# Moving one layer's value projection, half of its queries and its ones column to other steps of a software pipeline

## The chip, the cores and the metric

One core of one Trainium2 chip. The metric is the device time of one execution of the whole program in microseconds (us), as a median over several runs. Engines: PE (TensorE, matmuls and transposes; PEld is its loading of weights), DVE (VectorE), ACT (ScalarE), POOL (GpSimd), SP (SyncE, which here only issues DMAs). The engines run their own instruction streams in order and meet at semaphores.

## The reference, cut to what matters

Sixteen sequences (256 rows, 256 features, 16 heads of 16) go through two blocks, which the kernel treats as three layers of attention and a feed-forward:

```
# first block
z  = mha(x, x, Wq1, Wk1, Wv1, mask0, causal=True)          # layer 0
x1 = layernorm(x + z, ln1)
z  = mha(x1, context, Wq2, Wk2, Wv2, mask1, causal=False)  # layer 1
x2 = layernorm(x1 + z, ln2)
z  = relu(x2 @ fc1.T + b1) * mask0                         # feed-forward
x3 = layernorm(x2 + (z @ fc2.T + b2) * mask0, ln3)
# second block
q, k, v = x3 @ Wq.T + bq, ctx @ Wk.T + bk, ctx @ Wv.T + bv # layer 2
attn = softmax(where(key_mask, q k.T / sqrt(16), -inf))
out  = layernorm(x3 + (attn v) @ Wo.T + bo)
```

Layer 2's keys and values come from the context alone, its queries from x3, the output of the feed-forward.

## The kernel before

**Units and slots.** One sequence in one layer is a unit; there are 48. They are ordered in four groups of four sequences: four units of layer 0, four of layer 1, four of layer 2, then the next group. A unit's work is spread over several slots, and each slot has 16 steps, one for each head. In slot s, step n, each engine first does the maxima of unit s - 1, head n; from step 4 on the scores of unit s - 2, head n - 4 (steps 0 to 3: the last four heads of unit s - 3); then the value products of four heads where a group of four is complete (steps 9, 13, 1, and `last_values` in step 5); and then the tasks that the table `TASKS` lists for that step. An entry `("v_a", 0, (2,))` says: task v_a for unit s - 0, if that unit is of layer 2. There are 51 slots. Every engine runs through the same table and does its own part of each task, so the table is the order of five instruction streams at once: moving an entry moves it on every engine that has a part in it. The slots in which the new unit is of layer 2 are 8 to 11, 20 to 23, 32 to 35 and 44 to 47.

**The tasks that matter here.** PE's parts stand in lines 592 to 763, ACT's in 787 to 860, DVE's in 906 to 1040, POOL's in 443 to 497.

- maxima (PE L657 to L663, DVE L957, L960): products of queries and keys into one of two banks `mb`, and their row maxima. PE may write a bank only when DVE has reduced what lay there two products before (L653).
- scores (PE L689 to L695, ACT L824): the products again, with the maxima taken off, into one of two banks `eb`; ACT takes the exponentials.
- values (PE L711), take_o (ACT L829), o_T (PE L721: eight transposes, four for each half, o_T0 and o_T1, each into a bank of its own), divide (DVE L975 reciprocals, L978 z): the attention's output.
- q_a, q_b (PE L592 to L603): the two halves of the queries. After q_b ACT takes them (L805 in layer 2), POOL makes their low part (L447, `low_part`: what the rounding to 16 bits left out), and SP sends high and low part into the tile `stack`, from which maxima and scores read (L351 to L376). In layer 2 SP sends the keys first, then the queries, then the key bias. k_a, k_b: the keys, likewise.
- v_a, v_b (PE L620 to L627, twelve matmuls), take_v (DVE L946 in layer 2): values into the tile `vt`.
- key_on (DVE L936, L938): the ones column of `vt`, 1 where the key is not masked: a comparison on 128 x 2 elements and a copy to 128 x 32.
- keep_T (PE L642, DVE L929): the same column for layers 0 and 1.
- residual (DVE L988, L1013), norm (DVE L996, L999, L1001, which writes `var_eps`; POOL L465, the root), scaled (DVE L1026, which writes xn; POOL L477 and L484, gain and bias; after layer 1 also L481 and L487). ffn_norm and ffn_scaled are the same for the feed-forward's layer norm.
- x_T and ffn_T (PE L583, ACT L835): four transposes of xn, for the next layer's queries and the feed-forward. fc1 and fc2 (PE L548) are the feed-forward's products.
- q_a of layer 2 waits until ACT has taken ffn_T's transposes out of their bank (L599).

**Banks.** All projections, transposes and small products share three PSUM banks `pj`, given out in turn in the order in which the tasks stand in the table (lines 157 to 179). A job waits until the job three before it has been read:

```
self.jobs[u, name] = Job(n % BANKS, self.by_bank[n % BANKS])
...
if job.turn:
    pe.wait_ge(pj_free[job.bank], job.turn)
```

In slots 21 and 22 the jobs come, before the change, as max_T, fc2, k, ffn_T, o_T0, o_T1, q, v, x_T, fc1.

**Lines of a step.** DVE and PE both go through step 6 of a layer-2 slot like this: maxima, scores, ffn_T, o_T and divide; through steps 8 to 12: maxima and scores, norm (step 8), v_a (9), v_b, take_v and scaled (10), x_T (12).

Of the kernel before, what the change touches and what calls it, by code (L numbers as in the profile page):

```python
# [72 lines left out]
ANY = (0, 1, 2)  # L73

TASKS = {
    0: [("max_T", 2, ANY), ("keep_T", 1, (1,)), ("fc2_a", 4, (1,)), ("q_a", 0, (0,)), ("row_mask", 4, (0,))],
    1: [("take_v", 1, (0,)), ("fc2_b", 4, (1,)), ("mask0", 1, (0,)), ("ffn_residual", 4, (1,))],
    2: [("k_a", 0, (2,)), ("mask_row", 4, (0,)), ("q_a", 0, (1,))],
    3: [("ffn_norm", 4, (1,)), ("k_b", 0, (2,)), ("q_b", 0, (0,))],
    4: [("q_b", 0, (1,)), ("q0", 0, (1,)), ("ffn_scaled", 4, (1,))],  # L80
    5: [("last_values", 3, ANY), ("key_on", 0, (2,)), ("q0", 0, (0,)), ("take_o1", 3, ANY), ("k_a", 0, (1,))],
    6: [("ffn_T", 4, (1,)), ("o_T", 3, ANY), ("divide", 3, ANY), ("split_x", -1, (0,)), ("k_a", 0, (0,))],
    7: [("residual", 3, (1,)), ("k_b", 0, (1,)), ("q_a", 0, (2,)), ("q_b", 0, (2,)), ("k_b", 0, (0,)),
        ("residual", 3, (0,))],
    8: [("z_T", 3, (2,)), ("norm", 3, (0, 1))],
    9: [("v_a", 0, (2,)), ("e0", 0, (1,))],
    10: [("v_b", 0, (2,)), ("wo_a", 3, (2,)), ("take_v", 0, (2,)), ("scaled", 3, (1,)), ("wo_b", 3, (2,)),
        ("v_a", 0, (1,)), ("scaled", 3, (0,)), ("v_b", 0, (1,)), ("residual", 3, (2,))],
    11: [("take_v", 0, (1,)), ("e0", 0, (0,)), ("count", 0, (0, 1))],
    12: [("x_T", 3, (1,))],  # L90
    13: [("norm", 3, (2,)), ("keep_T", 0, (0,)), ("take_o0", 2, ANY), ("split_context", 2, (0,)),
        ("x_T", 3, (0,))],
    14: [("v_a", 0, (0,)), ("fc1_a", 3, (1,)), ("fc1_b", 3, (1,))],
    15: [("v_b", 0, (0,)), ("scaled", 3, (2,))],
}
# [1034 lines left out]
```

## Time and profile before

| what | value |
|---|---|
| median of 3 runs | 1136.61 us (1135.19 to 1137.93) |
| the profiled execution: its own time | 1139.87 us |
| the profiled execution: span from first to last instruction | 1137.6 us |
| busy: PE, DVE, ACT, POOL | 1034.0, 834.6, 697.4, 440.4 us |
| mean granted clock of TensorE | 0.973 |

The page gives each engine's busy time, the chain that ended last (followed back from the last instruction, at each step to what released it), and groups of instructions by line. The timeline gives instructions in order of time with the start, the duration, and in brackets how long the engine sat idle before them and who released it. Adjacent instructions of the same line stand in one row with their count. Matmuls overlap: a row's duration reaches to the end of its last matmul, and the next row can start before it.

### The profile page before, as it was taken

To read this page: it belongs to the slowest core of one execution; us is meant where nothing else is said; L and a number is where in the kernel's file an instruction comes from. 1 tells how busy PE (TensorE), PEld (TensorE's weight loads), DVE (VectorE), ACT (ScalarE), POOL (GpSimd) and SP (SyncE) were. 2 spreads that over 40 slices of the span, in tenths; PEclk is the share of its full clock that TensorE was granted. 3 is DMA by queue.
4 is the path that set the end of the run, shared out by engine and by line. 5 is a ranking of instruction groups with operands and counts; after the bars stand their busy time and mean duration, and the time that the engine had idled before them with its cause. 6 is when DMAs were issued, how large, how long until landed. Compare 5 with 4: busy or idle time off the path is not lost.

```text
span 1137.6 us, 26218 instructions
## 1 busy us (share of the span) xinstructions
PE 1034.0 (91%) x10112; PEld 757.1 (67%) x10112; DVE 834.6 (73%) x1891; ACT 697.4 (61%) x1400; POOL 440.4 (39%) x379
## 2 busy tenths in 40 slices
PE   5699999998999999989999999999899999998985
PEld 3477766666778766666677776666678876665642
DVE  7567787677777887776877778677777787777662
ACT  2356666666656676666665667656666666666562
POOL 5124444334233444443333444333423343444222
PEclk7799999999999999999999999999999999999997
DMA  6753332234444423233345333223443432323200
GB/s 137 182 88 56 63 61 39 39 48 85 85 76 90 72 39 58 39 57 53 75 95 101 58 66 50 39 39 48 85 86 77 95 67 39 57 46 51 38 20 19
DMA packets 82362, 74.43 MB, mean 65 GB/s; under 512 B 11664, under 2 KB 82112, under 8 KB 82112
## 3 DMA queue, kind: packets, MB, share of 16 engines
q1 hardware_dynamic: 82240, 72.77, 35.6%
q8 instruction: 81, 1.33, 0.6%
q14 instruction: 41, 0.34, 0.1%
HBM read 17.54 MB, written 4.20 MB: 19 GB/s over the span
## 4 chain that ended last, share of the span: by engine, by line
PE 56%; DVE 23%; DVEq 6%; ACT 4%; issue 4%; DMA 3%; POOL 1%; SPq 1%; ACTq 1%; POOLq 0%
PE pj L548 14%; PE po L711 11%; DVE rowmax L960 10%; PE pj L556 7%; DVEq L891 5%; PE mb L663 5%; PE eb L695 4%; PE pj L721 3%; DVE xn L1026 2%; DMA stack<-len_bias 2%; DVE y L988 2%; PE eb L689 2%; PE mb L659 2%; DVE stats L996 2%; ACT probs L824 2%
## 5 line engine op out<-in xcount | busy, mean ns | idle before, releaser
L824 ACT ACTIVATE probs<-eb 128x512 f32<-128x512 f32 (+1 forms) x768 | 417.8, 564 | 299.3 <-PE eb L695 164.6
L960 DVE TENSOR_REDUCE rowmax<-mb 128x2 f16<-128x512 f32 x512 | 339.7, 693 | 101.6 <-PE mb L663 89.7
L663 PE MATMUL mb<-stack 65*128 65x256 f16 x1024 | 198.5, 275 | 20.1 <-DVE rowmax L960 14.6
L695 PE MATMUL eb<-stack 66*128 66x256 f16 x1024 | 196.4, 273 | 4.4 <-ACT probs L824 1.4
L447 POOL TENSOR_TENSOR hl<-qk,hl 128x512 f16<-128x512 f32 x96 | 113.7, 1184 | 216.4 <-ACTq L808 216.2
L711 PE MATMUL po<-probs,vt 128*32 128x256 f32 x3072 | 194.9, 372 | 1.0 <-ACT probs L824 1.0
L957 DVE TENSOR_REDUCE blockmax<-mb 128x3 f16<-128x384 f32 x256 | 138.4, 556 | 49.6 <-PE mb L660 42.5
L465 POOL TENSOR_TENSOR rstd<-var_eps,minus_half 128x2 f32<-128x2 f32 x64 | 44.9, 702 | 288.8 <-DVE var_eps L1001 288.8
L663 PEld LDWEIGHTS mb<-stack 65*128 65x128 f16 x1024 | 86.8, 98 | 87.3 <-DVE rowmax L960 50.5
L711 PEld LDWEIGHTS po<-probs,vt 128*32 128x32 f32 x3072 | 80.8, 109 | 68.7 <-issue 28.3
L695 PEld LDWEIGHTS eb<-stack 66*128 66x128 f16 x1024 | 94.9, 98 | 26.2 <-ACT probs L824 12.6
L548 PE MATMUL pj<-xT,w_sb 128*128 128x256 f32 x384 | 98.8, 394 | 0.0
L477 POOL TENSOR_TENSOR x<-xn,rows_sb 128x512 f32<-128x512 f32 x48 | 61.0, 1272 | 51.8 <-DVEq L1030 51.8
L548 PEld LDWEIGHTS pj<-xT,w_sb 128*128 128x128 f32 x384 | 70.5, 197 | 10.1
L689 PE MATMUL eb<-stack 66*128 66x256 f16 x256 | 70.4, 275 | 5.4 <-DMA stack<-negmax 4.0
L657 PE MATMUL mb<-stack 65*128 65x128 f16 x256 | 58.0, 226 | 15.8 <-DMA stack<-len_bias 8.3
L659 PE MATMUL mb<-stack 65*128 65x256 f16 x256 | 71.6, 280 | 0.0
L829 ACT COPY oT<-po 128x512 f32<-128x512 f32 x96 | 56.5, 588 | 19.2 <-PE po L711 19.2
L1026 DVE TENSOR_SCALAR xn<-y,meanvar,rstd 128x256 f32<-128x256 f32 x128 | 60.0, 510 | 6.0 <-POOL rstd L465 6.0
L556 PE MATMUL pj<-x_hl,w_hl 128*128 128x256 f16 x384 | 57.2, 291 | 7.4 <-DVE w_hl L1057 7.4
L484 POOL TENSOR_TENSOR x<-x,rows_sb 128x512 f32<-128x512 f32 x48 | 61.0, 1271 | 7.1 <-issue 0.4
L494 POOL TENSOR_TENSOR ctxm<-ctx_hl,mrow 128x1024 f16<-128x1024 f16 x16 | 34.2, 2138 | 70.2 <-ACTq L842 70.2
(111 smaller groups left out, 1852.1 us busy)
## 6 DMA issues: line engine op xcount, KB each, us to landing
stack<-hl SPq DMA_DIRECT2D x384, 128.0 KB, 4.1
stage<-in_xT SPq DMA_DIRECT2D x16, 256.0 KB, 3.7
x<-in_x SPq DMA_DIRECT2D x16, 256.0 KB, 2.8
stage<-in_ctxT SPq DMA_DIRECT2D x16, 256.0 KB, 3.3
out_y<-xn SPq DMA_DIRECT2D x16, 256.0 KB, 2.2
rows_sb<-in_rows SPq DMA_DIRECT2D x1, 1408.0 KB, 9.2
w_sb<-in_weights SPq DMA_DIRECT2D x1, 1280.0 KB, 13.3
stack<-negmax SPq DMA_DIRECT2D x48, 8.0 KB, 1.8
```

The lines of the kernel that those rows point to most:

```text
L447: pool.tensor_tensor(hl[u % 2][:, side, 1], qk[u % 2][:, side], hl[u % 2][:, side, 0], ALU.subtract).then_inc(lo_ready, 1)
L548: mm = pe.matmul(dst, lhs(k), rhs(k), start=(k == 0), stop=(k == KT - 1))
L556: mm = pe.matmul(dst, lhs(a, k), rhs(b, k), start=(n == 0), stop=(n == len(order_of_parts) - 1))
L659: pe.matmul(dst[:, P:3 * P], st[rws, 0, h, P:SEQ], st[rws, 1, h, :], start=True, stop=False)
L663: mm = pe.matmul(dst[:, t * SEQ:(t + 1) * SEQ], st[rws, 0, h, t * P:(t + 1) * P], st[rws, 1, h, :], start=True, stop=True)
L689: pe.matmul(dst[:, 0:SEQ], st[:, 1, h, 0:P], st[:, 0, h, :], start=True, stop=False)
L695: mm = pe.matmul(dst[:, t * SEQ:(t + 1) * SEQ], st[:, 1, h, t * P:(t + 1) * P], st[:, 0, h, :], start=True, stop=True)
L711: mm = pe.matmul(po[VW * j:VW * (j + 1), g % 2, lo:SEQ], vt[u % VTILES][:, t, HG * g + j, :], pr[:, j, t * SEQ:t * SEQ + SEQ - lo], start= ...
L824: act.activation(probs[g % 2][:, h % HG, 0:cols_used], eb[n % 2][:, 0:cols_used], ACT.Exp, scale=SCALE).then_inc(probs_ready, 1)
L957: dve.tensor_reduce(blocks[:, h, :], src[:, 0:3 * P].rearrange("p (b t) -> p b t", b=3), AX_X, ALU.max).then_inc(mb_free, 1)
L960: dve.tensor_reduce(most[:, :, h], src[:].rearrange("p (t k) -> p t k", t=ST), AX_X, ALU.max).then_inc(mb_free, 1)
L1026: a = dve.tensor_scalar(xn[:, t, :], y[:, t, :], meanvar[:, t, 0:1], rstd[:, t:t + 1], ALU.subtract, ALU.mult)
```

## The change

Only the table changes. In layer 2, v_a, v_b and take_v go from steps 9 and 10 to step 6, ahead of ffn_T; q_b goes from step 7 to step 8, ahead of the norm; key_on goes from step 5 to step 11. In layer 1, keep_T goes from step 0 of the following slot to its step 1. In layer 0, q_a goes from step 0 to the end of step 1. In step 13 and in step 1 two neighbours change places.

```diff
 TASKS = {
-    0: [("max_T", 2, ANY), ("keep_T", 1, (1,)), ("fc2_a", 4, (1,)), ("q_a", 0, (0,)), ("row_mask", 4, (0,))],
-    1: [("take_v", 1, (0,)), ("fc2_b", 4, (1,)), ("mask0", 1, (0,)), ("ffn_residual", 4, (1,))],
+    0: [("max_T", 2, ANY), ("fc2_a", 4, (1,)), ("row_mask", 4, (0,))],
+    1: [("mask0", 1, (0,)), ("take_v", 1, (0,)), ("keep_T", 1, (1,)), ("fc2_b", 4, (1,)),
+        ("ffn_residual", 4, (1,)), ("q_a", 0, (0,))],
...
-    5: [("last_values", 3, ANY), ("key_on", 0, (2,)), ("q0", 0, (0,)), ("take_o1", 3, ANY), ("k_a", 0, (1,))],
-    6: [("ffn_T", 4, (1,)), ("o_T", 3, ANY), ("divide", 3, ANY), ("split_x", -1, (0,)), ("k_a", 0, (0,))],
-    7: [("residual", 3, (1,)), ("k_b", 0, (1,)), ("q_a", 0, (2,)), ("q_b", 0, (2,)), ("k_b", 0, (0,)),
+    5: [("last_values", 3, ANY), ("q0", 0, (0,)), ("take_o1", 3, ANY), ("k_a", 0, (1,))],
+    6: [("v_a", 0, (2,)), ("v_b", 0, (2,)), ("take_v", 0, (2,)), ("ffn_T", 4, (1,)), ("o_T", 3, ANY),
+        ("divide", 3, ANY), ("split_x", -1, (0,)), ("k_a", 0, (0,))],
+    7: [("residual", 3, (1,)), ("k_b", 0, (1,)), ("q_a", 0, (2,)), ("k_b", 0, (0,)),
         ("residual", 3, (0,))],
-    8: [("z_T", 3, (2,)), ("norm", 3, (0, 1))],
-    9: [("v_a", 0, (2,)), ("e0", 0, (1,))],
-    10: [("v_b", 0, (2,)), ("wo_a", 3, (2,)), ("take_v", 0, (2,)), ("scaled", 3, (1,)), ("wo_b", 3, (2,)),
+    8: [("q_b", 0, (2,)), ("z_T", 3, (2,)), ("norm", 3, (0, 1))],
+    9: [("e0", 0, (1,))],
+    10: [("wo_a", 3, (2,)), ("scaled", 3, (1,)), ("wo_b", 3, (2,)),
         ("v_a", 0, (1,)), ("scaled", 3, (0,)), ("v_b", 0, (1,)), ("residual", 3, (2,))],
-    11: [("take_v", 0, (1,)), ("e0", 0, (0,)), ("count", 0, (0, 1))],
+    11: [("take_v", 0, (1,)), ("e0", 0, (0,)), ("count", 0, (0, 1)), ("key_on", 0, (2,))],
     12: [("x_T", 3, (1,))],
-    13: [("norm", 3, (2,)), ("keep_T", 0, (0,)), ("take_o0", 2, ANY), ("split_context", 2, (0,)),
-        ("x_T", 3, (0,))],
+    13: [("norm", 3, (2,)), ("split_context", 2, (0,)), ("keep_T", 0, (0,)), ("take_o0", 2, ANY), ("x_T", 3, (0,))],
...
 }
```

## Rows read from the trace of the kernel before

**Rows 1.** The page, chain that ended last: shares of the span by engine.

```profile
PE 56%; DVE 23%; DVEq 6%; ACT 4%; issue 4%; DMA 3%; POOL 1%; SPq 1%; ACTq 1%; POOLq 0%
```

**Rows 2.** Timeline of slot 20, PE: start, duration, engine, out<-in, [idle before].

```profile
451.95 0.66 PE L583 MATMUL pj<-ident,xn 128*128 128x128 f32 x4 [0.94 <-DVE xn L1026]
452.44 1.04 PE L721 MATMUL pj<-ident,oT 128*128 128x128 f32 x8
...
453.81 1.97 PE L548 MATMUL pj<-xT,w_sb 128*128 128x256 f32 x8
...
457.66 0.83 PE L556 MATMUL pj<-w_hl,ctx_hl 128*128 128x256 f16 x6
458.33 0.38 PE L663 MATMUL mb<-stack 65*128 65x256 f16 x2
...
458.77 0.82 PE L556 MATMUL pj<-w_hl,ctx_hl 128*128 128x256 f16 x6
...
461.41 0.66 PE L583 MATMUL pj<-ident,xn 128*128 128x128 f32 x4 [0.69 <-DVE xn L1026]
462.25 0.39 PE L663 MATMUL mb<-stack 65*128 65x256 f16 x2 [0.18 <-DVE rowmax L960]
...
466.41 0.38 PE L663 MATMUL mb<-stack 65*128 65x256 f16 x2
```

**Rows 3.** Timeline of slot 20, DVE.

```profile
452.03 0.70 DVE L960 TENSOR_REDUCE rowmax<-mb 128x2 f16<-128x512 f32 x1
452.63 0.68 DVE L936 TENSOR_SCALAR key_on<-key_i 128x2 f32<-128x2 int32 x1
453.39 0.20 DVE L938 COPY vt<-key_on 128x32 f32<-128x32 f32 x1
453.48 0.69 DVE L960 TENSOR_REDUCE rowmax<-mb 128x2 f16<-128x512 f32 x1
...
454.51 0.76 DVE L978 TENSOR_TENSOR z<-pj,rden 128x256 f32<-128x256 f32 x2
...
458.69 0.17 DVE L1001 TENSOR_SCALAR var_eps<-meanvar 128x2 f32<-128x2 f32 x1
...
459.97 0.75 DVE L946 SCALAR_TENSOR_TENSOR vt<-pj,rows_sb 128x256 f32<-128x256 f32 x2
460.63 0.73 DVE L1026 TENSOR_SCALAR xn<-y,meanvar,rstd 128x256 f32<-128x256 f32 x2
```

**Rows 4.** Timeline of slot 24, PE.

```profile
550.38 1.09 PE L721 MATMUL pj<-ident,oT 128*128 128x128 f32 x8 [0.56 <-ACT oT L829]
```

**Rows 5.** Timeline of slot 24, DVE.

```profile
551.84 0.76 DVE L978 TENSOR_TENSOR z<-pj,rden 128x256 f32<-128x256 f32 x2
```

**Rows 6.** Timeline at the start of slot 24, PE: m_0, behind slot 23.

```profile
542.86 0.38 PE L663 MATMUL mb<-stack 65*128 65x256 f16 x2 [0.69 <-DVE rowmax L960]
```

**Rows 7.** Timeline of slot 20, POOL.

```profile
453.43 1.27 POOL L484 TENSOR_TENSOR x<-x,rows_sb 128x512 f32<-128x512 f32 x1
457.49 1.16 POOL L447 TENSOR_TENSOR hl<-qk,hl 128x512 f16<-128x512 f32 x1 [2.79 <-ACTq L808]
459.00 0.70 POOL L465 TENSOR_TENSOR rstd<-var_eps,minus_half 128x2 f32<-128x2 f32 x1 [0.36 <-DVE var_eps L1001]
...
462.71 1.04 POOL L481 TENSOR_TENSOR ffn_bias<-rows_sb,mask 128x512 f32<-128x512 f32 x1
```

**Rows 8.** Timeline of slot 33, POOL.

```profile
754.26 1.16 POOL L447 TENSOR_TENSOR hl<-qk,hl 128x512 f16<-128x512 f32 x1 [4.33 <-ACTq L808]
```

**Rows 9.** Timeline of slot 33, DVE.

```profile
754.74 0.70 DVE L1001 TENSOR_SCALAR var_eps<-meanvar 128x2 f32<-128x2 f32 x1
```

**Rows 10.** Timeline of slot 20, SP (DMA issues).

```profile
460.05 0.61 SPq L376 DMA_DIRECT2D stack<-key_bias  x1
```

**Rows 11.** DMA issues of the whole run: KB each, median us to landing.

```profile
stack<-key_bias SPq DMA_DIRECT2D x16, 8.0 KB, 3.9
```

**Rows 12.** Stretch 512.6-516: us, busy of PE, PEld, DVE, ACT, POOL, granted clock, DMA.

```profile
512.60:516.00 3.40, 3.40 (x24) 1.82 (x23) 1.36 (x3) 1.88 (x4) 3.12 (x4) 0.52 0.32 60
```

## The prediction

> **What bounds the kernel now.** I read the chain that ended last first: most of it is TensorE, a quarter VectorE [rows 1]. So the work hops between the two, and a moved instruction counts only where its engine holds the chain. Then I read the timelines of the four engines over one layer-2 slot, since nearly all of the diff lies there. Layer-2 slots are 8 to 11, 20 to 23, 32 to 35 and 44 to 47, sixteen of the 51; the one shown is slot 20. I call m_n and s_n the products for maxima and for scores that step n issues.
>
> What to see: between steps 5 and 13 TensorE has gaps and VectorE has none. PE idles 0.94 us in front of the feed-forward's transposes at 451.95 and 0.69 us in front of those of x at 461.41, both times for an xn that VectorE has only just written, and m_13 at 462.25 waits for VectorE's maxima of step 11 [rows 2]. VectorE runs from m_5 at 452.03 to the scaled xn at 460.63 without a gap [rows 3]. From 462.25 to the next slot's step 5 PE issues back to back. The slot is therefore one chain: VectorE from m_5 to the maxima of step 11, then PE. Three slots of every four are like this (twelve, call them A); the fourth of a group (11, 23, 35, 47, call them B) has no layer norm in step 8.
>
> **Values from steps 9 and 10 to step 6.** Twelve matmuls, 0.67 us per six (457.66 to 458.33) [rows 2], 1.34 us in all. At their old place they lie beside VectorE's chain, so taking them out of steps 9 and 10 frees PE and shortens nothing. At the new place they start at 451.01 at the latest (451.95 less 0.94), end at 452.35, and fill the first gap. The transposes of the feed-forward then start 0.4 us late, which delays nothing by itself, since VectorE is not back for them before 453. Price on PE: zero both ways, covered by VectorE's chain; without that cover the gain would be at most 1.34 us a slot.
>
> **take_v on VectorE, and a bank.** It costs 0.66 us of VectorE (459.97 to 460.63) [rows 3] at either place, so moving it within the chain is neutral. But the projection banks go round in threes in task order: max_T, fc2, k, v, then ffn_T, o_T0, o_T1, so that the second half of o_T now takes the bank of v and must wait until take_v has read it. The new times: m_5 452.03; with key_on gone m_6 at 452.63; take_v 0.60 later at 453.23, its last result 0.75 on, at 453.98. PE follows 0.05 later (xn ends at 461.36, PE starts at 461.41 [rows 2, 3]), so o_T1 starts at 454.03. In slot 24, where VectorE waits for o_T, z starts 1.46 after the first of the eight transposes (550.38 to 551.84) [rows 4, 5], so 1.02 after the fifth, as four take some 0.44 (a bit under half of 1.04 [rows 2]): here at 455.05. Before it was 454.51 [rows 3]. Without the bank it would be 454.32 (less key_on's 0.85, plus 0.66), so the wait costs 0.73, and VectorE is 0.54 late although key_on has left the front.
>
> **key_on from step 5 to step 11.** It took 0.85 us of the chain (452.63 to 453.48) [rows 3], most of it blocked: its first instruction lasts 0.68 us on two elements. That 0.85 is in the times above. Behind the maxima of step 11 it delays only those of step 12, which PE needs two steps later, behind m_13, s_13 and sixteen value matmuls; I cost it at nothing in A. The cover is thin: these take about 1.5 us, and key_on and the maxima of step 12 nearly as much. In B there is no such cover: there m_0 of the next slot waits 0.69 us on VectorE [rows 6], and the 0.34 us of an unblocked key_on goes through: 0.17 for a tiny operation such as var_eps, 0.08 to the copy, 0.09 from there [rows 3]. 4 x 0.34, less what PE saves there: take 1.2 us; bounds 0 and 4 x 0.85.
>
> **The second half of the queries to step 8.** Before, PE reached q at 453.81 and POOL's low part of q began at 457.49 and ended at 458.65, just ahead of var_eps at 458.69 [rows 2, 3, 7]. From o_T's start to q were 1.37 us (452.44 to 453.81). Now q's first half starts behind o_T1: 454.03 + 1.37 less 0.44 = 454.96, 1.15 late; m_8 and s_8 then come between its halves, 0.44 us (458.33 to 458.77). So the low part begins near 457.49 + 1.59 = 459.08 and ends 1.16 later, at 460.24. var_eps is due at 458.69 + 0.54 = 459.23, inside it. Slot 33 shows what then happens: a low part of 754.26 to 755.42 and a var_eps from 754.74 to 755.44, four times as long as the 0.17 of slot 20 [rows 3, 8, 9]. Behind var_eps stand m_9 and m_10, behind these the scaled xn: POOL's queue holds the root behind the low part as well. From the end of var_eps to take_v are 1.11 us, for m_9 and m_10 (458.86 to 459.97 [rows 3]). var_eps now ends 0.02 behind the low part, as in slot 33, at 460.26 instead of 459.40, 0.86 late; take_v being gone, xn starts 1.11 later, at 461.37 instead of 460.63: -0.85 + 0.73 + 0.86 = +0.74 us, and m_13 with it. If the low part came after var_eps, the root would still wait for it: 460.4 + 0.70 for the root = 461.1, +0.5. I take +0.7 in A, between 0.5 and 0.74: 12 x 0.7 = 8.4 us.
>
> SP: the four transfers of q's rows go last before the key bias, issued at 460.05 and landing 3.9 us later, at 463.95 [rows 10, 11]; m_0 of the next slot comes at 466.41 [rows 2]. Moved by 1.6 us it lands at 465.6: cost nothing, 1.5 us of cover left in A, about 1 in B.
>
> **What moves at no price.** keep_T of layer 1 and q_a of layer 0 go from step 0 to step 1 on a PE that issues them back to back either way; their readers come two steps later or more. The rest of the diff changes the order of tasks on different engines. Bounds: -0.1 to +0.1 us in 32 slots.
>
> **The clock.** The granted clock stands at 1.2 instead of 2.4 GHz after 512.6 [rows 12]: 3.4 us at 0.52, so some 1.6 us lost. There are five such falls in the slots, four right behind the waits of steps 11 to 13 in A, one behind step 6. The change takes 1.34 us of PE work out of steps 9 and 10 and fills step 6: PE idles longest just where most falls begin. Not shown how many more: bounded by -5 and +7 (all twelve A slots); I take eight in A and none at step 6, three more in all, 3 x 1.6 = 4.9 us.
>
> **Sum**: 8.4 + 1.2 + 4.9 = +14.5 us on the profiled execution's 1139.9 (span 1137.6 and 2.3 around it), which lies 3.3 above the median of 1136.6; so 1151.1.
>
> **Rivals.**
> First, *faster*: key_on's 0.85 leaves the chain and stays out. It decides at the sum of the two new waits: the forecast has 0.73 at the bank and 0.86 at var_eps; below 0.85 together the slot gets shorter, and where both are hidden the gain is 12 x 0.85 = 10.2, less 1.2 for B: 1127.6. For it: key_on's share of VectorE's chain is in the rows, and nothing in the trace before shows o_T waiting for a bank. Against: the bank follows from the order of tasks, and the low part is moved by PE's own program. Chance 0.15.
> Second, *no net change*: only one of the two waits comes, and the clock falls as often as before: -0.85 + 0.73 or 0.86, 0.1 us a slot or less, 1136.6 within 2.3. Chance 0.12.
> Third, *much slower through key_on*: at step 11 POOL runs two operations of the layer norm back to back, the second from 462.71 for 1.04 us [rows 7]. If key_on's copy is held through that one, the maxima of step 12 come 0.9 us later, PE waits 0.8 at m_14, 12 x 0.8 = 9.6 on top: 1160.7. The row speaks against it: the copy ran at 453.39 in 0.20 us while POOL's operation from 453.43 took its usual 1.27 [rows 3, 7]; neither held the other. Chance 0.13. The Trainium skill has the rule that would make it so: its page "SBUF — State Buffer" (SBUF: two separate sides) says that an fp32 copy from SBUF to SBUF runs in a mode that locks out GpSimd and is locked out by it; by it the sum is this rival's.
>
> **Numbers.** Forecast 0.60 (1142 to 1160), rivals 0.15, 0.12, 0.13. The range 1136 to 1163 holds the forecast, the third rival and half of the second. A measurement of this kernel tells 0.2%, 2.3 us, from no change: faster 0.15, same 0.12, slower 0.73.
>
> **What would show it.** In the changed profile's A slots: o_T1 starting some 0.06 behind take_v with PE idle about a microsecond before it; var_eps lasting 0.8 to 1.2 us under POOL's low part; A slots of 25.6 us where the clock holds; key_on at step 11 ending with POOL's first operation. I am wrong if o_T runs through, if var_eps takes 0.17, or if A slots get shorter.

## The result and the profile after

The changed kernel takes **1168.2 us** (median of 6 runs, 1163.46 to 1172.34) against 1135.9 for the kernel before (6 runs), a ratio of 1.0288 (95% interval 1.0251 to 1.0325). It is slower, as forecast, but by 32.3 us in place of 14.5, and lies above the range.

The profiled execution of the changed kernel took 1163.46 us (span 1161.3, mean granted clock 0.956). Line numbers are those of before plus one. On its page, first the busy times, then the chain that ended last ([rows 1] before), then two of the costliest groups of instructions:

```profile
PE 1050.6 (90%) x10112; PEld 766.0 (66%) x10112; DVE 851.4 (73%) x1891; ACT 697.0 (60%) x1400; POOL 439.8 (38%) x379
...
PE 59%; DVE 23%; DVEq 5%; DMA 4%; issue 3%; ACT 3%; POOL 1%; SPq 1%; ACTq 1%; POOLq 0%
...
L664 PE MATMUL mb<-stack 65*128 65x256 f16 x1024 | 201.9, 279 | 38.8 <-DVE rowmax L961 34.6
...
L722 PE MATMUL pj<-ident,oT 128*128 128x128 f32 x384 | 54.5, 278 | 18.0 <-DVE vt L947 13.3
```

The same 10112 matmuls are busy for 16.6 us longer (1034.0 before): there is no more work, but the mean granted clock is lower (0.956 against 0.973). L722, o_T, now waits 13.3 us for take_v, a wait that the kernel before does not have. L664, the products for maxima, waits 34.6 us for VectorE's maxima (14.6 before).

Where does it happen? Slot lengths, from one max_T (the first transposes of a slot on PE) to the next, added up by kind of slot, in us:

| slots | before | after | difference |
|---|---|---|---|
| A (12) | 307.7 | 330.6 | +22.9 |
| B (4) | 98.8 | 100.3 | +1.5 |
| layers 0 and 1 (31) | 652.3 | 652.3 | 0.0 |

So it is nearly all in A. Slot 9 of the changed kernel begins at 199.95 and has its clock at 2.4 GHz throughout. Timeline, PE:

```profile
208.58 1.48 PE L557 MATMUL pj<-w_hl,ctx_hl 128*128 128x256 f16 x12
209.89 0.60 PE L584 MATMUL pj<-ident,xn 128*128 128x128 f32 x4
210.33 0.60 PE L722 MATMUL pj<-ident,oT 128*128 128x128 f32 x4
211.71 0.66 PE L722 MATMUL pj<-ident,oT 128*128 128x128 f32 x4 [0.78 <-DVE vt L947]
...
218.52 0.39 PE L664 MATMUL mb<-stack 65*128 65x256 f16 x2 [1.56 <-DVE rowmax L961]
...
219.76 0.66 PE L584 MATMUL pj<-ident,xn 128*128 128x128 f32 x4
220.59 0.39 PE L664 MATMUL mb<-stack 65*128 65x256 f16 x2 [0.18 <-DVE rowmax L961]
...
221.13 1.07 PE L712 MATMUL po<-probs,vt 128*32 128x256 f32 x16
222.79 0.39 PE L664 MATMUL mb<-stack 65*128 65x256 f16 x2 [0.58 <-DVE rowmax L961]
```

Timeline of the same slot, DVE:

```profile
210.91 0.75 DVE L947 SCALAR_TENSOR_TENSOR vt<-pj,rows_sb 128x256 f32<-128x256 f32 x2
...
212.73 0.76 DVE L979 TENSOR_TENSOR z<-pj,rden 128x256 f32<-128x256 f32 x2
...
216.91 0.96 DVE L1002 TENSOR_SCALAR var_eps<-meanvar 128x2 f32<-128x2 f32 x1
...
218.98 0.72 DVE L1027 TENSOR_SCALAR xn<-y,meanvar,rstd 128x256 f32<-128x256 f32 x2
219.84 0.70 DVE L961 TENSOR_REDUCE rowmax<-mb 128x2 f16<-128x512 f32 x1
220.45 0.68 DVE L937 TENSOR_SCALAR key_on<-key_i 128x2 f32<-128x2 int32 x1
221.19 0.95 DVE L939 COPY vt<-key_on 128x32 f32<-128x32 f32 x1
222.05 1.28 DVE L961 TENSOR_REDUCE rowmax<-mb 128x2 f16<-128x512 f32 x2
```

And POOL:

```profile
216.69 1.15 POOL L448 TENSOR_TENSOR hl<-qk,hl 128x512 f16<-128x512 f32 x1 [4.30 <-ACTq L809]
217.94 0.70 POOL L466 TENSOR_TENSOR rstd<-var_eps,minus_half 128x2 f32<-128x2 f32 x1
219.83 1.27 POOL L478 TENSOR_TENSOR x<-xn,rows_sb 128x512 f32<-128x512 f32 x1 [1.19 <-DVEq L1031]
221.06 1.04 POOL L482 TENSOR_TENSOR ffn_bias<-rows_sb,mask 128x512 f32<-128x512 f32 x1
```

Three delays are to be seen. **The bank**: the values fill the gap that was there in front of the feed-forward's transposes; o_T1 then starts at 211.71, 0.05 behind the end of take_v (210.91 + 0.75), after 0.78 us of idleness. **var_eps**: 0.96 us in place of the 0.17 of [rows 3], ending 0.03 behind POOL's low part (216.69 + 1.15 = 217.84). Together they bring m_13 to 220.59 - 199.95 = 20.64 us after the slot's start. In slot 21 of the kernel before, which begins with the first of these two PE rows, m_13 is the second, and 487.19 - 467.15 = 20.04:

```profile
467.15 0.28 PE L675 MATMUL pj<-ident,rowmax 128*128 128x128 f16 x2
...
487.19 0.39 PE L663 MATMUL mb<-stack 65*128 65x256 f16 x2 [0.18 <-DVE rowmax L960]
```

**key_on**: its comparison ends with POOL's first operation (221.13 and 221.10), and its copy, 0.20 us in [rows 3], takes 0.95 and ends at 222.14, just behind POOL's second (222.10). The maxima of step 12 follow at 222.05, and PE has run out of work: it idles 0.58 us at m_14.

The clock, by stretches of slot 21 (us, then busy of PE, PEld, DVE, ACT, POOL, granted clock, DMA):

```profile
490.80:494.80 4.00, 2.50 (x20) 1.44 (x24) 3.79 (x8) 2.60 (x6) 2.72 (x4) 1.00 0.80 127
494.80:498.40 3.60, 3.60 (x23) 2.01 (x24) 2.81 (x4) 1.92 (x4) 3.32 (x3) 0.53 0.09 11
```

TensorE was busy for 2.50 of 4.00 us, behind it the clock stands at 1.2 GHz. Read through the whole run in this way, the changed kernel has such falls in all A slots but one, in five of them two in a row. That makes 16 stretches of some 3.4 us in A, and one more in slot 36 (layer 0), against 5 before ([rows 12] shows one).

### The profile page after: what moved, and what is told of

The parts are those of the page before. It is cut to its first block, busy times and chain, and to the rows that moved or that the text cites. A ratio compares the mean times of both kernels' runs of the same rounds, so it can differ in the third digit from the quotient of the medians.

```text
span 1161.3 us, 26218 instructions
## 1 busy us (share of the span) xinstructions
PE 1050.6 (90%) x10112; PEld 766.0 (66%) x10112; DVE 851.4 (73%) x1891; ACT 697.0 (60%) x1400; POOL 439.8 (38%) x379
## 4 chain that ended last, share of the span: by engine, by line
PE 59%; DVE 23%; DVEq 5%; DMA 4%; issue 3%; ACT 3%; POOL 1%; SPq 1%; ACTq 1%; POOLq 0%
PE pj L549 14%; PE po L712 11%; DVE rowmax L961 9%; PE pj L557 7%; PE mb L664 6%; PE eb L696 5%; DVEq L892 5%; PE pj L722 4%; DMA stack<-len_bias 2%; DVE y L989 2%; DVE xn L1027 2%; PE mb L660 2%; PE eb L690 2%; PE pj L584 2%; DVE stats L997 2%
## 5 line engine op out<-in xcount | busy, mean ns | idle before, releaser
L664 PE MATMUL mb<-stack 65*128 65x256 f16 x1024 | 201.9, 279 | 38.8 <-DVE rowmax L961 34.6
L696 PE MATMUL eb<-stack 66*128 66x256 f16 x1024 | 200.6, 278 | 4.5 <-ACT probs L825 1.4
L712 PE MATMUL po<-probs,vt 128*32 128x256 f32 x3072 | 201.7, 382 | 1.0 <-ACT probs L825 1.0
L664 PEld LDWEIGHTS mb<-stack 65*128 65x128 f16 x1024 | 88.1, 99 | 109.8 <-DVE rowmax L961 72.6
L549 PE MATMUL pj<-xT,w_sb 128*128 128x256 f32 x384 | 102.6, 398 | 0.0
L690 PE MATMUL eb<-stack 66*128 66x256 f16 x256 | 70.4, 275 | 3.6 <-DMA stack<-negmax 3.6
L660 PE MATMUL mb<-stack 65*128 65x256 f16 x256 | 71.5, 279 | 0.0
L722 PE MATMUL pj<-ident,oT 128*128 128x128 f32 x384 | 54.5, 278 | 18.0 <-DVE vt L947 13.3
```

The source lines that it names most:

```text
L549: mm = pe.matmul(dst, lhs(k), rhs(k), start=(k == 0), stop=(k == KT - 1))
L660: pe.matmul(dst[:, P:3 * P], st[rws, 0, h, P:SEQ], st[rws, 1, h, :], start=True, stop=False)
L664: mm = pe.matmul(dst[:, t * SEQ:(t + 1) * SEQ], st[rws, 0, h, t * P:(t + 1) * P], st[rws, 1, h, :], start=True, stop=True)
L690: pe.matmul(dst[:, 0:SEQ], st[:, 1, h, 0:P], st[:, 0, h, :], start=True, stop=False)
L696: mm = pe.matmul(dst[:, t * SEQ:(t + 1) * SEQ], st[:, 1, h, t * P:(t + 1) * P], st[:, 0, h, :], start=True, stop=True)
L712: mm = pe.matmul(po[VW * j:VW * (j + 1), g % 2, lo:SEQ], vt[u % VTILES][:, t, HG * g + j, :], pr[:, j, t * SEQ:t * SEQ + SEQ - lo], start= ...
```

## The experiments

Slot lengths are those of slots without a fall of the clock. The kernel before was measured again beside each group of kernels (1135.4 to 1137.5).

**1. Four parts, each alone on the kernel before.** First the values:

```diff
+    6: [("v_a", 0, (2,)), ("v_b", 0, (2,)), ("take_v", 0, (2,)), ("ffn_T", 4, (1,)), ...
-    9: [("v_a", 0, (2,)), ("e0", 0, (1,))],
-    10: [("v_b", 0, (2,)), ("wo_a", 3, (2,)), ("take_v", 0, (2,)), ...
+    9: [("e0", 0, (1,))],
+    10: [("wo_a", 3, (2,)), ...
```

> The kernel before with v_a, v_b and take_v of layer 2 moved to step 6, nothing else. Theory (bank): key_on still stands in front, so take_v ends near 454.8 in slot 20's clock and the second half of o_T starts 0.05 behind it; PE idles 1.5 to 1.8 us there, var_eps again falls under POOL's low part, A slots grow by about 1.2 us without any clock fall: 1150 to 1160 us with the clock. Rival (the clock alone makes the loss): o_T runs through, A slots without a fall keep 24.9 us, and only the number of falls grows. Rival (key_on's move alone makes the loss): no change, 1136 within 3.

Measured: 1163.98 us, ratio 1.0253 (1.0224 to 1.0283), A 25.95 to 26.13, B 25.66 and 25.72. Timeline of slot 9, PE, then DVE:

```profile
211.11 0.66 PE L721 MATMUL pj<-ident,oT 128*128 128x128 f32 x4 [1.62 <-DVE vt L946]
```

```profile
208.86 0.68 DVE L936 TENSOR_SCALAR key_on<-key_i 128x2 f32<-128x2 int32 x1
...
210.31 0.75 DVE L946 SCALAR_TENSOR_TENSOR vt<-pj,rows_sb 128x256 f32<-128x256 f32 x2
```

With key_on still in front of take_v the wait for the bank is 1.62 us, 0.84 more than in the changed kernel: key_on's 0.85 is indeed what the change takes out of that chain. The mechanism is the theory's. The time lies 4 us above its range; the clock fell in 12 stretches of layer 2's slots.

Then key_on alone:

```diff
-    5: [("last_values", 3, ANY), ("key_on", 0, (2,)), ...
+    5: [("last_values", 3, ANY), ...
-    11: [..., ("count", 0, (0, 1))],
+    11: [..., ("count", 0, (0, 1)), ("key_on", 0, (2,))],
```

> The kernel before with key_on moved from step 5 to step 11, nothing else. Theory (its copy is held by POOL's second operation): xn of step 10 and m_13 come 0.85 us earlier, but the copy lasts 0.9 instead of 0.2 us, m_14 waits 0.5 to 0.7 us, A slots change by -0.3 to 0, B slots by +0.3: 1136 within 4. Rival (the copy is free, as the prediction had it): A slots 0.8 us shorter, 1127 within 3.

Measured: 1142.11 us, ratio 1.0050 (1.0030 to 1.0071), A 25.32 to 25.53 (25.70 in slot 33): 0.45 longer, where it should have been up to 0.3 shorter. The expectation missed in slot length and in time (1136 within 4). Slot 21, DVE, then POOL:

```profile
488.70 0.68 DVE L936 TENSOR_SCALAR key_on<-key_i 128x2 f32<-128x2 int32 x1
489.45 0.95 DVE L938 COPY vt<-key_on 128x32 f32<-128x32 f32 x1
```

```profile
488.09 1.27 POOL L477 TENSOR_TENSOR x<-xn,rows_sb 128x512 f32<-128x512 f32 x1 [1.78 <-DVEq L1030]
489.31 1.04 POOL L481 TENSOR_TENSOR ffn_bias<-rows_sb,mask 128x512 f32<-128x512 f32 x1
```

The copy is held to the end of POOL's second operation (489.31 + 1.04 = 490.35; the copy ends at 490.40) without the rest of the change. What was gained in front was small: var_eps came under the low part (0.65 us in slot 21), and xn was only 0.2 us earlier.

The second half of the queries alone:

```diff
-    7: [..., ("q_a", 0, (2,)), ("q_b", 0, (2,)), ("k_b", 0, (0,)),
+    7: [..., ("q_a", 0, (2,)), ("k_b", 0, (0,)),
-    8: [("z_T", 3, (2,)), ...
+    8: [("q_b", 0, (2,)), ("z_T", 3, (2,)), ...
```

> The kernel before with q_b of layer 2 moved from step 7 to step 8, nothing else. Theory (the low part gets in the way of var_eps): the low part starts 0.44 us later, near 457.9 in slot 20's clock, var_eps lasts 0.4 to 0.5 us, A slots grow by 0.2 to 0.4 us: 1138 to 1143. Rival (only together with the bank wait does it cost anything): var_eps stays at 0.17 us, 1136 within 2.

Measured: 1139.34 us, ratio 1.0039 (1.0015 to 1.0063), A 25.11 to 25.31 (+0.25), B 24.72 as before; var_eps in slot 21 takes 0.41 us in place of 0.17. And what is left of the diff, in steps 0, 1 and 13:

> The kernel before with only the moves in layers 0 and 1 and the changed order of neighbours (keep_T and q_a from step 0 to step 1, steps 1 and 13). Theory: nothing on the path, 1136 within 2. Rival: these 32 slots lose some of the time, more than 3 us slower.

Measured: 1135.16 us, ratio 0.9984 (0.9964 to 1.0004): nothing.

**2. The clock in the changed kernel.** Twelve matmuls into the bank that x's transposes take next, in step 10, where PE waits 1.56 us for m_11:

```diff
-    10: [("wo_a", 3, (2,)), ...
+    10: [("fill", 3, (1,)), ("wo_a", 3, (2,)), ...
+                def fill(u):
+                    if layer_of(u + 3) < 2:
+                        return
+                    dst = bank(u, "x_T")
+                    for t in range(ST):
+                        split_rows_by_feature(dst, ctx_hl[seq_of(u)], WV3, t)
```

> The changed kernel with twelve more matmuls on PE at the end of step 10 in the A slots, into the bank that x's transposes overwrite; nothing reads them. Theory (half of the loss is the clock): they fit in the 1.56 us that PE waits there, A slots without a fall stay at 26.2 us, the sixteen stretches of 3.4 us at 1.2 GHz become at most five, and the time drops by 8 to 14 us against the changed kernel, to 1154 to 1160. Rival (the clock costs nothing that the waits do not hide): the falls go, the time stays at 1168 within 3. Rival (PE is the bound there): 12 to 16 us slower.

Measured: 1149.39 us, ratio to before 1.0118 (1.0100 to 1.0137), so 18.8 us less than the changed kernel (1168.2) with more work in it, and more than the 8 to 14 expected (the two profiled executions differ by 14.4). A slots are 26.2 to 26.3 with one of 26.6, as the undisturbed one of the changed kernel, B 25.1, and none of them has a fall. The stretches of slot 21 that answer to those above:

```profile
488.40:492.40 4.00, 3.53 (x31) 2.12 (x29) 3.83 (x7) 2.59 (x6) 2.72 (x4) 1.00 0.79 126
492.40:496.00 3.60, 3.01 (x29) 2.14 (x29) 2.73 (x4) 1.98 (x4) 3.31 (x3) 1.00 0.08 8
```

PE is busy for 3.53 us in place of 2.50, and the clock stays at 2.4 GHz. The wait at m_14 is as it was:

```profile
494.03 0.39 PE L664 MATMUL mb<-stack 65*128 65x256 f16 x2 [0.59 <-DVE rowmax L969]
```

**3. key_on elsewhere in the changed kernel.** First in step 2, then, as that had a price of its own, in step 1, where VectorE idles 0.92 and 1.58 us around m_1:

```diff
-    11: [..., ("count", 0, (0, 1)), ("key_on", 0, (2,))],
+    11: [..., ("count", 0, (0, 1))],
-    2: [("k_a", 0, (2,)), ...
+    2: [("key_on", 0, (2,)), ("k_a", 0, (2,)), ...
```

> The changed kernel with key_on in step 2 instead of step 11, where VectorE waits for PE. Theory (the copy held behind POOL's second operation): the 0.58 us before m_14 go, A slots without a fall 25.6 instead of 26.2, B slots 24.7 instead of 25.1: 7 to 9 us faster than the changed kernel, 1159 to 1161, more if falls go too. Rival (m_14 waits for the maxima for another reason): A slots stay at 26.2.

Measured: 1159.15 us, ratio 1.0206 (1.0189 to 1.0222), A 25.94 and 26.01. The wait at m_14 is gone, but at step 2 key_on stands in the feed-forward's chain on VectorE and costs 0.33 us there.

```diff
-    1: [("mask0", 1, (0,)), ("take_v", 1, (0,)), ("keep_T", 1, (1,)), ...
+    1: [("mask0", 1, (0,)), ("take_v", 1, (0,)), ("key_on", 0, (2,)), ("keep_T", 1, (1,)), ...
-    11: [..., ("count", 0, (0, 1)), ("key_on", 0, (2,))],
+    11: [..., ("count", 0, (0, 1))],
```

> The changed kernel with key_on in step 1 in place of step 11. It is the change with key_on really at no price, as the prediction had costed it. Theory (the wait at m_14 is key_on's copy held behind GpSimd's second operation, and nothing else): TensorE waits for nothing at m_14, A slots without a fall 25.5 to 25.6, B 24.7 to 24.8, so 16.7 us of chain shrink to 8 or 9; with the clock still falling in most A slots about 1150 to 1156. Rival, that the copy is not what held m_14: A 26.2 as in the changed kernel, about 1165.

Measured: 1156.47 us, ratio 1.0182 (1.0151 to 1.0213), A 25.53 and 25.68 in the two A slots without a fall, B 24.70 to 24.77. Slot 10 begins at 226.87; PE:

```profile
247.51 0.39 PE L664 MATMUL mb<-stack 65*128 65x256 f16 x2 [0.18 <-DVE rowmax L961]
247.74 0.38 PE L696 MATMUL eb<-stack 66*128 66x256 f16 x2
248.05 1.07 PE L712 MATMUL po<-probs,vt 128*32 128x256 f32 x16
249.05 0.39 PE L664 MATMUL mb<-stack 65*128 65x256 f16 x2
```

m_13 comes at 20.64, exactly as in the changed kernel, and m_14 waits for nothing. A slots are 25.6 long, the length forecast for the change. The time is a little above the theory's 1150 to 1156: there are 14 stretches at 1.2 GHz in the other ten A slots, and 0.5 us is less than the interval.

**4. The values one step earlier in the changed kernel**, at the end of step 5, so that take_v stands in front of m_6's maxima:

```diff
-        ... ("take_o1", 3, ANY), ("k_a", 0, (1,))],
-    6: [("v_a", 0, (2,)), ("v_b", 0, (2,)), ("take_v", 0, (2,)), ("ffn_T", 4, (1,)), ...
+        ... ("take_o1", 3, ANY), ("k_a", 0, (1,)),
+        ("v_a", 0, (2,)), ("v_b", 0, (2,)), ("take_v", 0, (2,))],
+    6: [("ffn_T", 4, (1,)), ...
```

> The changed kernel with v_a, v_b and take_v at the end of step 5 instead of in front of step 6's tasks, so that VectorE reads the bank before the maxima of step 6. Theory (the bank): o_T's second half waits at most 0.3 instead of 0.78 us, everything behind it comes 0.4 to 0.65 us earlier, A slots without a fall 25.5 to 25.8: 5 to 10 us faster than the changed kernel. Rival (the wait is only the other side of the order of tasks, VectorE being the bound): z no earlier, 1168 within 3.

Measured: 1156.14 us, ratio 1.0180 (1.0158 to 1.0202). The wait for the bank halves, as PE's line of slot 9 shows (0.78 above), and xn is 0.5 us earlier; B slots are 0.6 shorter. The clock now falls in every A slot, 19 stretches in all. The kernel is 12.1 us faster than the changed one in the medians, more than the 5 to 10 expected; the two profiled executions differ by 3.2 only (1160.24 against 1163.46). The chain accounts for 12 x 0.5 + 4 x 0.6 = 8.4 of it, and where the rest comes from stays open.

```profile
211.84 0.66 PE L723 MATMUL pj<-ident,oT 128*128 128x128 f32 x4 [0.39 <-DVE vt L948]
```

**5. Versions of the kernel before.** key_on to step 2 and take_v to step 14, both out of the chain from m_5 to xn:

```diff
-    5: [("last_values", 3, ANY), ("key_on", 0, (2,)), ...
+    5: [("last_values", 3, ANY), ...
-    2: [("k_a", 0, (2,)), ...
+    2: [("key_on", 0, (2,)), ("k_a", 0, (2,)), ...
-    10: [..., ("wo_a", 3, (2,)), ("take_v", 0, (2,)), ...
+    10: [..., ("wo_a", 3, (2,)), ...
-    14: [("v_a", 0, (0,)), ...
+    14: [("take_v", 0, (2,)), ("v_a", 0, (0,)), ...
```

> The kernel before with key_on of layer 2 in step 2 and take_v of layer 2 in step 14, where VectorE waits for PE; the projections stay where they were. Theory (A slots are VectorE's chain): key_on gives 0.2 us, as var_eps then falls under the low part, take_v 0.66: A slots 24.0 to 24.2 without a fall, 10 us from them, fewer falls: 1118 to 1127. Rival (PE bounds the slots): 1136 within 4.

Measured: 1140.33 us, ratio 1.0053 (1.0029 to 1.0077): the expectation missed. 1.5 us of VectorE's work left the chain of A, but the slots became only 0.5 shorter (24.33 to 24.66): key_on cost 0.33 at step 2, and var_eps fell under the low part (0.65 us). B became 1.0 longer, probably because take_v at step 14 has no cover there; that was not tried by itself. In the profiled execution three falls also came in the slots right behind B (24, 36 and 48), which were 1.5 to 1.6 us longer than before.

Then what the others had shown, on the kernel before: key_on at step 1; six unread matmuls (one t in place of ST) in front of x_T in step 12, where PE idles 0.69 us; and both.

```diff
-    1: [("take_v", 1, (0,)), ("fc2_b", 4, (1,)), ...
+    1: [("take_v", 1, (0,)), ("key_on", 0, (2,)), ("fc2_b", 4, (1,)), ...
-    5: [("last_values", 3, ANY), ("key_on", 0, (2,)), ...
+    5: [("last_values", 3, ANY), ...
```

> The kernel before with key_on moved alone, from step 5 to step 1 in front of the feed-forward's residual, where VectorE idles 0.93 and 1.58 us in slot 20. Theory, that the 0.85 us of key_on leaves the chain but that var_eps then comes while GpSimd makes the low part and is held (as with key_on at step 11, where xn came only 0.2 earlier): A slots 24.6 to 24.8, B the same or 0.3 shorter, 1131 to 1135. Rival, that the whole 0.85 is gained: A 24.05, about 1126. Rival, that key_on at step 1 costs what it cost at step 2 (0.33 in front of the feed-forward's residual): no gain, 1136 or more.

```diff
-    12: [("x_T", 3, (1,))],
+    12: [("fill", 3, (1,)), ("x_T", 3, (1,))],
```

> The kernel before with six more matmuls in the twelve A slots, in step 12 in front of x's transposes, where TensorE idles 0.69 us waiting for xn (nothing reads what they write). Theory that a good part of the time hangs on the granted clock falling behind those waits: the chain is as before (A 24.9), the four falls behind the waits of steps 11 to 13 go, each 1.6 us, so about 1130 (4 x 1.6 below 1136). Rival, that the clock falls anyway, somewhere else, or that the extra matmuls hold x's transposes up: 1135 to 1142, with A slots of 25 or more, or the same number of falls at other steps.

> Both of the two before: key_on in step 1, and six unread matmuls in front of x's transposes in the A slots. If the two effects are separate the gains add: 1125 to 1129. If the fill only moves the falls, as b_key1.

Measured: key_on at step 1 **1131.31 us**, ratio 0.9954 (0.9937 to 0.9971), faster than both kernels; the fill alone 1133.7, 0.9983 (0.9964 to 1.0002); both 1130.4, 0.9947 (0.9925 to 0.9969). Slot 21 of the first, DVE, then POOL:

```profile
466.35 0.16 DVE L936 TENSOR_SCALAR key_on<-key_i 128x2 f32<-128x2 int32 x1
466.58 0.20 DVE L938 COPY vt<-key_on 128x32 f32<-128x32 f32 x1
...
481.56 0.70 DVE L1001 TENSOR_SCALAR var_eps<-meanvar 128x2 f32<-128x2 f32 x1
```

```profile
481.08 1.15 POOL L447 TENSOR_TENSOR hl<-qk,hl 128x512 f16<-128x512 f32 x1 [4.33 <-ACTq L808]
482.40 0.70 POOL L465 TENSOR_TENSOR rstd<-var_eps,minus_half 128x2 f32<-128x2 f32 x1 [0.17 <-DVE var_eps L1001]
```

Where POOL is idle, key_on's comparison takes 0.16 us and its copy 0.20. The 0.85 us taken out of the chain comes back for the most part at var_eps, now 0.70: A is 0.2 shorter (24.66 to 24.86). The fill left 2 falls of 5 in the profiled execution, and with key_on at step 1 none between the first 57 us and the last 7; but over the runs a gain from the fill alone cannot be told from none, nor the two together from key_on alone. On the kernel before, the forecast of 1130 for the fill was too good.

## Why the prediction was right in sign and wrong in size

Its sum was made on the profiled execution, so it is compared there first. A slots without a fall average 24.97 us in the kernel before with the fill (ten slots) and 26.30 in the changed one with the fill (twelve).

| term, us | forecast | measured, profiled executions |
|---|---|---|
| chain of A up to m_13 | 12 x 0.7 = 8.4 | 12 x 0.64 = 7.7 (25.53 and 25.68 against 24.87 and 25.07) |
| key_on's copy in A | 0 | 12 x 0.69 = 8.3 (26.30 less 24.97 less 0.64) |
| B | 1.2 | 1.5 |
| clock | 4.9 | 6.9 (22.9 less 7.7 and 8.3) |
| sum | 14.5 | 24.4, with -0.8 elsewhere 23.6 |

**The chain to m_13 was right**, term by term: key_on's 0.85 left, the bank of o_T1 gave it back (0.05 behind take_v; 1.62 us of wait with key_on in front, 0.78 without), var_eps was held to the end of the low part (0.96 us, forecast 0.8 to 1.2). The kernel with key_on at step 1 isolates it: A 25.6, as forecast. One detail missed: PE idled 0.78 in front of o_T1, not about a microsecond, as the values kept it busy for longer. **B was right**: 0.37 a slot, forecast 0.3, and gone when key_on leaves step 11 (24.77 and less).

**The step that failed is "I cost it at nothing in A"**, key_on at step 11. The third rival had the place, the wait at m_14, and nearly the price: 0.8 forecast, 0.58 of idle PE and 0.6 to 0.7 of slot length measured. The prediction had dismissed it with a row that could not bear it. In [rows 3, 7] the copy ran at 453.39 beside a POOL operation from 453.43 and was not held; but it had started 0.04 us *before* that operation, in the gap of 0.14 that POOL had left (452.02 + 1.27 = 453.29 to 453.43). The operation in front of that gap, on POOL in the kernel before:

```profile
452.02 1.27 POOL L477 TENSOR_TENSOR x<-xn,rows_sb 128x512 f32<-128x512 f32 x1 [0.60 <-DVEq L1030]
```

At step 11 POOL leaves no gap (221.10 and 221.06), the operation has started when the copy comes at 221.19, and the copy waits it out. So the prediction's own sign, key_on ending with POOL's first operation, came for the comparison only. The lone move of key_on, with the copy again at 0.95, and the disappearance of the wait at m_14 when key_on leaves, show that it is the copy at this place. The B slots of the changed kernel show that it is POOL: there POOL runs nothing at step 11, and the same two instructions take 0.16 and 0.20 us. DVE in slot 11:

```profile
273.53 0.16 DVE L937 TENSOR_SCALAR key_on<-key_i 128x2 f32<-128x2 int32 x1
273.76 0.20 DVE L939 COPY vt<-key_on 128x32 f32<-128x32 f32 x1
```

That the order of the starts decides, and not which operation POOL runs, no run shows for the copy, as none moved it by a few hundredths. The kernel before shows it for another VectorE instruction beside the same two POOL operations: `len_bias` (L922), part of the task count in layers 0 and 1. DVE in slots 7 and 16, then POOL:

```profile
168.67 0.34 DVE L922 TENSOR_SCALAR len_bias<-iota,length 16x256 f16<-16x256 f32 x1
...
376.20 1.41 DVE L922 TENSOR_SCALAR len_bias<-iota,length 16x256 f16<-16x256 f32 x1
```

```profile
168.78 1.13 POOL L481 TENSOR_TENSOR ffn_bias<-rows_sb,mask 128x512 f32<-128x512 f32 x1
...
376.18 1.28 POOL L484 TENSOR_TENSOR x<-x,rows_sb 128x512 f32<-128x512 f32 x1
```

L481, which holds the copy at step 11 (there L482), does not hold a len_bias that starts 0.11 ahead of it. L484, which did not hold the copy, holds a len_bias that starts 0.02 behind it for 1.41 us in place of 0.34. The Trainium skill says just that: its page "SBUF — State Buffer" (SBUF: two separate sides) has it that of two such operations whichever "starts first gets the pair for the whole instruction; the other fully blocks." The trace agrees, as far as VectorE waits: 0.95 in place of 0.20, ending 0.04 behind POOL's. In the other direction it agrees in part: L481 takes 1.13 where len_bias runs 0.23 us into it and 1.04 otherwise [rows 7], but POOL's operation from 453.43, into which the copy runs 0.16 us, took its usual 1.27.

**The clock was forecast too low, more so in the medians.** Eight stretches in A were forecast (their price 3 x 1.6 is 4.8, not 4.9, which changes nothing); 16 came, in eleven slots. In the profiled executions they cost 15.0 us in A (330.6 against 315.6 with the fill), against 8.1 before (307.7 less 12 x 24.97). That is 6.9 more, not far from the 4.9, but by luck: there are eleven stretches more and not three, and each costs 0.94 us (15.0 by 16) and not 1.6. Presumably part of a stretch lies over waits; that was not tried. But the profiled execution of the changed kernel was the fastest of its six and 4.7 us below its median, that of the kernel before 4.0 above its own. The prediction carried the difference of one execution over to a median. In the medians 32.3 less some 17.5 for chain, copy and B leaves about 15 for the clock, three times the forecast. The fill shows that it is the clock: 18.8 us of the changed kernel's time go when PE is given work that nothing reads, which is more than 15 since the kernel before has falls of its own. Why one slot falls and the next does not isn't settled; the other five runs have granted clocks of 0.947 to 0.957, and the number of falls differs between executions.

**The other rivals**: "faster" and "no net change" were not what happened, since both waits came in full. The rest of the diff cost nothing, as costed.

The four parts alone add 1.1 + 0.45 + 0.25 + 0 = 1.8 us to A, together 1.3. My reading is that key_on's leaving helps the values, and that the low part is paid for once; no run takes these two apart.

## What to carry to other kernels

A tiny instruction on VectorE such as this comparison and this copy (0.16 and 0.20 us) can cost what is left of the operation that GpSimd is running when it comes (0.68 and 0.95 here): read the other engine's timeline at the new place, and ask for each operation there which of the two starts first. One row where two such operations lie side by side without delay proves nothing, until their starts are compared to the hundredth. When work is moved off TensorE's waiting stretches, look at the granted clock there: here that cost nearly as much (about 15 us) as all the new waits together (17.5), and twelve unread matmuls a slot gave it back. On the kernel before, with 5 such stretches in place of 16, six of them gave nothing that can be told from none.

## What the runs showed that I had not expected

Twelve matmuls that nothing reads, put in front of a wait, made the changed kernel 18.8 us faster, and no layer-2 slot of the profiled execution had a fall left. And falls come two in a row: the clock went down at 1044 and came back at 1051 in the changed kernel, and stood at 0.50 in the second half of that, although PE was busy throughout:

```profile
1047.60:1051.20 3.60, 3.60 (x11) 2.88 (x11) 0.70 (x1) 1.18 (x2) 1.26 (x1) 0.50 0.00 0
```
